# An adaLN transformer block: the FFN weights in serial pieces of 512 KB, issued after the first transposed scores

## The diff under test

SyncE no longer issues the FFN weights at the start. It waits until the first transposed local scores are there (t_done[0], sample 0), issues the FFN pack (606 KB), waits for its landing, and then issues ten pieces of 512 KB, each after the one in front has landed: four of TW1, two of TW2, two of TW2_whole, two of TW1_whole. The waits of the readers count the new number of pieces. On VectorE, the layer-norm statistics of sample 1 move ahead of the expanded keys of sample 0.

```diff
--- before.py
+++ after.py
@@ -235,11 +235,22 @@
             sp.dma_start(attn_in[:, GATES_NEXT:], ins["attn_pack"][:, GATES_NEXT:]).then_inc(attn_loaded, 16)
             for b in range(2, B):
                 sp.dma_start(x_all[:, b], ins["x_rows"][:, b]).then_inc(x_loaded[b], 16)
+            sp.wait_ge(t_done[0], 1)
             sp.dma_start(ffn_in[:], ins["ffn_pack"]).then_inc(ffn_loaded, 16)
-            sp.dma_start(TW1[:], ins["TW1_rows"]).then_inc(tw_loaded, 16)
-            sp.dma_start(TW2[:, 0], ins["TW2_rows"]).then_inc(tw_loaded, 16)
-            sp.dma_start(TW2_whole[:], ins["TW2_whole"]).then_inc(whole_2_loaded, 16)
-            sp.dma_start(TW1_whole[:], ins["TW1_whole"]).then_inc(whole_1_loaded, 16)
+            sp.wait_ge(ffn_loaded, 16)
+            for k in range(PASSES):
+                for t in range(0, BT, 2):
+                    sp.dma_start(TW1[:, k, t:t + 2], ins["TW1_rows"][:, k, t:t + 2]).then_inc(tw_loaded, 16)
+                    sp.wait_ge(tw_loaded, 16 * (2 * k + t // 2 + 1))
+            for t in range(0, BT, 2):
+                sp.dma_start(TW2[:, 0, t:t + 2], ins["TW2_rows"][:, t:t + 2]).then_inc(tw_loaded, 16)
+                sp.wait_ge(tw_loaded, 16 * (2 * PASSES + t // 2 + 1))
+            for e in range(0, EW, 2):
+                sp.dma_start(TW2_whole[:, e:e + 2], ins["TW2_whole"][:, e:e + 2]).then_inc(whole_2_loaded, 16)
+                sp.wait_ge(whole_2_loaded, 16 * (e // 2 + 1))
+            for e in range(0, EW, 2):
+                sp.dma_start(TW1_whole[:, e:e + 2], ins["TW1_whole"][:, e:e + 2]).then_inc(whole_1_loaded, 16)
+                sp.wait_ge(whole_1_loaded, 16 * (e // 2 + 1))
             for b in range(B):
                 sp.wait_ge(o_ready, b + 1)
                 sp.dma_start(out[:, b], x_all[:, b]).then_inc(stored, 16)
@@ -293,7 +304,7 @@
                 pool.wait_ge(g_rows_ready, b + 1)
                 if b == 0:
                     pool.wait_ge(ffn_loaded, 16)
-                    pool.wait_ge(whole_1_loaded, 16)
+                    pool.wait_ge(whole_1_loaded, 16 * (EW // 2))
                 for e in range(EW):
                     n = EW * b + e
                     nc.gpsimd.tensor_tensor(W1_term[:, e % 2], TW1_whole[:, e],
@@ -589,7 +600,7 @@
             def whole_experts_2(b, experts):
 
                 if b == 0:
-                    dve.wait_ge(whole_2_loaded, 16)
+                    dve.wait_ge(whole_2_loaded, 16 * (EW // 2))
                 else:
                     dve.wait_ge(mW2_ready, b)
                 for e in experts:
@@ -631,12 +642,12 @@
             dve.wait_ge(wg_done, 1)
             nc.vector.tensor_copy(wg[:], MB[1][:, 0:2 * H]).then_inc(wg_ready, 1)
             pooled(0)
+            dve.wait_ge(x_loaded[1], 16)
+            statistics(LN1, 1)
             dve.wait_ge(qk_done, 1)
             dve.wait_ge(ones_ready, 1)
             nc.vector.tensor_tensor(KM[:, 0, :, W:KW], bc(TB[0][:, S:2 * S], [P, HG, S], 1), bc(C["head_scale"], [P, HG, S], 2),
                                     ALU.mult).then_inc(km_ready, 1)
-            dve.wait_ge(x_loaded[1], 16)
-            statistics(LN1, 1)
             latent_values(0)
             dve.wait_ge(x_loaded[2], 16)
             statistics(LN1, 2)
@@ -1034,7 +1045,7 @@
 
             def mix_1(b):
                 if b == 0:
-                    pe.wait_ge(tw_loaded, 32)
+                    pe.wait_ge(tw_loaded, 16 * (2 * PASSES + 2))
                     pe.wait_ge(g_rows_ready, 2)
                 else:
                     pe.wait_ge(mW1_ready, b)
```

## What the kernel has to compute

```python
mod = (silu(c) @ wmod).reshape(32, 6, 1, -1)      # sa, ca, ga, sb, cb, gb; gates kept off zero
h = layernorm(x) * (1 + ca) + sa
x = x + ga * attention(h)   # 16 heads, local window of 32, plus 8 latent heads over 64 pooled latents
h = layernorm(x) * (1 + cb) + sb
g = mean_s(relu(h @ gate_w1.T + gate_b1) @ gate_w2.T + gate_b2)   # 8 coefficients for each sample
mW1 = W1 + sum_e g[e] * TW1[e];  mb1 = b1 + g @ Tb1               # TW1: 8 x 512 x 128
mW2 = W2 + sum_e g[e] * TW2[e];  mb2 = b2 + g @ Tb2               # TW2: 8 x 128 x 512
x = x + gb * (gelu(h @ mW1.T + mb1) @ mW2.T + mb2)
```

## The kernel as it stood

| | before |
|---|---|
| time, median of 3 runs | 126.36 us (126.33 to 126.84) |
| time of the profiled execution | 125.31 us |
| its span on the slowest core (core 2) | 123.5 us |
| spans of the other cores | 120.9 to 122.9 us |
| mean granted TensorE clock, core 2 | 0.945 |
| busy: PE, DVE, ACT, POOL | 85%, 63%, 37%, 39% |
| granted clock by fortieths (3.09 us each) | 9999955557999... then 9 to the end |
| DMA busy tenths by fortieths | 3999999991000... then nearly 0 |
| the FFN loads: issue to landing | 9.4 us (606 KB), 15.4 us (2 MB), 18.5 us and a median of 21.6 us (1 MB each) |

### Profiler output for the unedited kernel

One profiled execution on the slowest core, in us unless ns is written; L12 is line 12 of the kernel. 1 busy time (PEld: TensorE's weight loads), 2 busy tenths in 40 slices (PEclk: granted clock), 3 DMA queues, 4 the chain that ended last, 5 costly groups with the idle time before them and its releaser, 6 DMA issues.

```text
span 123.5 us, 4380 instructions; the slowest of 8 cores (120.9 to 123.5 us)
## 1 busy us (share of the span) xinstructions
PE 104.9 (85%) x1893; PEld 68.9 (56%) x1893; DVE 78.3 (63%) x184; ACT 45.9 (37%) x112; POOL 48.7 (39%) x72
## 2 busy tenths in 40 slices
PE   6997129689958989599979898999988999999981
PEld 2365123465646756476847566678753654754550
DVE  0657930408500889904899558998998994694921
ACT  1334502427547004356035431364743016332260
POOL 4304824818860000684000399905999330000000
PEclk9999955557999999999999999999999999999999
DMA  3999999991000000000000000000000001001011
GB/s 96 185 242 307 323 313 329 334 300 42 0 5 0 5 0 3 5 5 3 5 5 0 5 0 5 0 0 5 5 0 0 5 3 42 0 0 48 0 42 42
DMA packets 3043, 8.38 MB, mean 68 GB/s; under 512 B 464, under 2 KB 2256, under 8 KB 2512
## 3 DMA queue, kind: packets, MB, share of 16 engines
q1 hardware_dynamic: 2448, 7.73, 20.3%
q10 hardware_dynamic: 576, 0.37, 1.2%
HBM read 7.58 MB, written 0.52 MB: 66 GB/s over the span
## 4 chain that ended last, share of the span: by engine, by line
PE 73%; DVE 9%; issue 9%; ACT 6%; POOL 1%; POOLq 0%
PE TB L885 7%; PE SC L1025 7%; PE SC L868 6%; PE TB L1065 6%; PE TB L931 6%; PE SC L975 5%; PE SC L1052 4%; DVE W_part L597 4%; PE MB L902 3%; PE TB L825 3%; PE SC L860 2%; PE TB L764 2%; ACT PL L458 2%; PE TB L797 2%; PE MB L821 2%
## 5 line engine op out<-in xcount | busy, mean ns | idle before, releaser
L543 DVE TENSOR_REDUCE mx<-SC 128x8 f32<-128x512 f32 x16 | 10.9, 678 | 5.5 <-PE SC L868 5.5
L280 POOL TENSOR_TENSOR KM<-K_ch,const_in 128x1024 f32<-128x1024 f32 x3 | 5.7, 1893 | 18.1 <-ACT K_ch L361 18.1
L260 POOL TENSOR_TENSOR ve<-mv,eps_row 128x2 f32<-128x2 f32 x8 | 1.6, 195 | 27.4 <-DVE mv L507 27.4
L681 DVE RECIPROCAL lrec<-MB 128x128 f32<-128x128 f32 x4 | 3.8, 958 | 12.8 <-PE MB L902 12.8
L597 DVE SCALAR_TENSOR_TENSOR W_part<-TW_whole,g_rows,W_part 128x512 f32<-128x512 f32 x12 | 11.6, 964 | 0.4
L550 DVE TENSOR_TENSOR SL<-SC,mx 128x512 f32<-128x512 f32 x16 | 11.1, 692 | 0.6
L470 ACT ACTIVATE PT<-TB 128x512 f32<-128x512 f32 x16 | 8.9, 595 | 5.8 <-PE TB L885 5.8
L885 PE MATMUL TB<-const_in,SL 128*128 128x128 f32 x64 | 9.1, 280 | 1.6 <-ACT PL L458 1.3
L1025 PE MATMUL SC<-TW,Gd 128*32 128x512 f32 x80 | 10.4, 598 | 0.0
L868 PE MATMUL SC<-KM,QT 32*32 32x256 f32 x256 | 9.9, 406 | 0.4 <-issue 0.4
L931 PE MATMUL TB<-VBD,PT 128*32 128x36 f32 x480 | 9.6, 246 | 0.0
(11 more groups left out here) (154 smaller groups left out, 213.0 us busy)
## 6 DMA issues: line engine op xcount, KB each, us to landing
TW<-in_TW_rows SPq DMA_DIRECT2D x1, 2048.0 KB, 15.4
TW_whole<-in_TW_whole SPq DMA_DIRECT2D x2, 1024.0 KB, 21.6
TW<-in_TW_rows SPq DMA_DIRECT2D x1, 1024.0 KB, 18.5
ffn_in<-in_ffn_pack SPq DMA_DIRECT2D x1, 606.0 KB, 9.4
x_all<-in_x_rows SPq DMA_DIRECT2D x4, 128.0 KB, 6.7
out_rows<-x_all SPq DMA_DIRECT2D x4, 128.0 KB, 1.7
wmod<-in_L_wmod SPq DMA_DIRECT2D x1, 256.0 KB, 6.4
attn_in<-in_attn_pack SPq DMA_DIRECT2D x1, 225.0 KB, 5.2
```

Source lines behind the costliest of these rows:

```text
L543: nc.vector.tensor_reduce(mx[:, q, :], SC[q][:].rearrange("p (h j) -> p h j", h=8), AX.X, ALU.max).then_inc(mx_ready[q], 1)
```

## A guess before measuring

Where the change acts, the kernel was taken as bound by TensorE's stream of small instructions. The sum was 126.4 - 3.2 - 3.8 + 0.5 + 1.0 = about 120.9 us; the forecast was 120.7 us, range 117.0 to 125.0.

## On the chip

New time over old: 1.018, so slower.

| | before | after |
|---|---|---|
| time, median (and span) of 4 runs each | 126.34 us (125.91 to 126.84) | 129.09 us (128.77 to 130.28) |
| ratio, after to before | | 1.018 (95% interval 1.010 to 1.026) |
| slowest core of the profiled execution | 123.5 us (core 2) | 127.0 us (core 2) |
| fastest core | 120.9 us | 119.2 us |

The account below looks back on a forecast made before the run.

Parts of the forecast that it names:

- The gap at 14 us is a late fetch behind the weights, and goes: TensorE before the second sample's projections, from 13.95 us: 3.85 us of "issue" shrinks to between nothing and 1.4, gaining about 3.2 us.
- The clock stays up in that stage: TensorE after the 3.85 us gap: half clock for ten microseconds goes, halving at most 8.7 us of PE work; gain 3.8 us.
- the gain of the front: Stage from the second sample's first matmuls, freed of weights: about 3.2 us from the gap plus 3.8 us from the clock.
- The earlier layer-norm statistics of sample 1: VectorE's statistics of sample 1, moved earlier: a gain of some tenths at most.
- Fetches beside the weight traffic cost about 1 us in two or three gaps: Instruction fetches in 30 to 71 us meet weight traffic: about 1 us in two or three gaps, entered as +1.0 us.
- GpSimd waits some 7 us for the last piece, and 0.5 us of it reach the end: GpSimd's first product of whole experts begins at 71.0, wanted near 64; slack before the mixed weights leaves a 0.5 us loss.
- The rival that was named: 40 to 70 us: two gaps and fallen clock, or GpSimd's late sums hold the FFN; about 128 us, chance of slower 0.09.

## Afterwards

### Why the prediction was wrong

**Main cause.** The serial weight pieces run beside attention rounds 0 to 2 (the attention of samples 0 to 2), where TensorE works through dense small matmuls and needs new blocks of instructions. The blocks start to arrive late, TensorE stands still for 1.2 to 3.4 us once or twice, and the clock falls to 1.2 GHz in or behind most of these gaps. That the gaps are such waits shows in the traces: 82 gaps of over 1 us in which TensorE waited for no engine, over six kernels and all cores, each ended 1.2 to 1.6 us after a transfer of the instruction queue. With pieces of 32 KB in place of 512 KB and everything else kept (the mixed weights then are wrong), the kernel took 120.13 us beside 125.54 us of the kernel before; the changed kernel took 129.09 us beside 126.34. With the small pieces and two artificial gaps, of 1.99 and about 3 us, in the same two places, it took 128.34 us (one run, beside 127.47 us of the kernel before; the two gaps add up to 4.8 to 5.0 us there and to at most 4.0 in the changed kernel), and with the first gap alone 120.61 us. So the traffic makes the gaps, and two gaps of this kind, with the clock behind them, are enough for the loss.

**The gap at 14 us is a late fetch behind the weights, and goes: right.** It was said to shrink from 3.85 us to between nothing and 1.4. On the slowest core of the changed kernel the second sample's projections start 0.07 us after their input. In the kernel before, the 16 KB transfer of the instruction queue inside this gap began at 15.4 us, took 0.9 us, and TensorE went on at 17.8, 1.5 us after its end.

**The clock stays up in that stage: right on most cores, and the gain of the front was about right.** The sum had 3.2 us for the gap and 3.8 us for the clock, 7.0 in all; the slowest core won 6.05 us up to its first transposed latent scores, and the eight cores 4.5 to 7.6 us (mean 6.1). The 32 score matmuls went from 1.71 to 0.86 us. Two cores still had half clock there, core 2 3.4 us at 20 us and core 5 6.8 us at 19 us, and in all six traces of kernels with the weights deferred it was 13 of 48 cores. The earlier layer-norm statistics of sample 1 came with the same change; no run takes them out, so their part of the gain is not shown.

**Fetches beside the weight traffic cost about 1 us in two or three gaps: the step that failed.** The term was mis-sized by a factor of 6 to 10. Rounds 0 to 2 (from the first transposed latent scores of sample 0 to those of sample 2) grew by 5.8 us on average and by 9.5 us on core 2. On core 2 the two gaps grew from 0.37 and 1.44 to 2.04 and 1.95 us, 2.2 us together; the other 7.3 us are what 17 us of half clock cost (6.8 from 40.7 us, 10.2 from 50.9 us). The sum counted the gaps and left out the clock, although the old gap had just been priced with its clock. In the kernel before, the 1.44 us gap at 50.7 us had no half clock behind it, so that the rows gave no sign of it. With 0.5 us more, and another gap of 2 us some 10 us ahead of it, half clock followed.

**A queue of one piece was taken for harmless.** From the start of the weighted values of sample 0 to the start of the next instruction transfer went 0.5 to 1.3 us before the change, 1.6 to 3.0 us beside serial pieces, and 3.6 to 6.7 us with all pieces issued at once, while the transfer itself stayed at 0.9 to 1.4 us. So one piece in flight is better than eleven loads (131.29 us with all at once), and still delays this fetch by 1 to 2 us. The Trainium skill (DMA: Bandwidth & Descriptors, Queues, rings and completion order) has each DMA engine take turns between its queues packet by packet, a packet being typically 9 to 17 descriptors. By that rule a fetch would wait for about one packet. In this trace a record of the weights is 4,096 bytes and has a median of 0.159 us, and a piece is 128 of them, eight for each of 16 engines. If such a record is a descriptor, which no run here shows, a packet could hold an engine's whole share of a piece, as an estimate 8 x 0.159 = 1.3 us. The added 1 to 2 us beside serial pieces would agree with that; the 3.6 to 6.7 us with all pieces issued at once are longer, and there the measurement decides. Where in the path the fetch waits is open.

The Trainium skill (Runtime: NRT & Kernel Launch, Instruction fetch mechanics) tells of instruction blocks of 16 KiB that a sequencer fetches by a DMA queue of its own, at a cost that is mostly hidden. The trace agrees on the size: 15 transfers of 16,384 bytes on the instruction queue. It does not agree that the cost is hidden here: a gap of 1.44 us shows even with idle DMA engines.

**GpSimd waits some 7 us for the last piece, and 0.5 us of it reach the end: right on six cores, wrong on core 4, one of the two slowest, and on core 5.** A load was put at 3.7 us (medians of the pieces on core 2: 3.7 and 4.2 us) and the end of all eleven at 71 us. Over the cores they took 3.8 to 4.4 us each on average and ended at 71 to 79 us. GpSimd waited 2.6 to 7.5 us on seven cores. On core 4 three pieces took 5 us and more; GpSimd waited 13.0 us, sample 2's layer norm stood behind its sums in GpSimd's order, and TensorE's transpose of the normalized rows waited for it (us in total, times, longest):

```profile
PE MB L971 <- ACT xn L355: 6.4, 1, 6.4
```

Behind this wait core 4 had 6.8 us of half clock. Core 5 had 2.4 us of the same wait; the others none to speak of. With the two pieces that GpSimd needs loaded first, the wait was gone and the kernel still took 128.13 us (ratio 1.009, 1.005 to 1.013), so this is a second cause and not the main one. The changed kernel's ratio was 1.018 (1.010 to 1.026): the difference is 0.9%, but the intervals overlap, and the size is not shown.

**The spread between the cores was left out of the sum.** With 6.1 us won and 5.8 us lost on average, a typical core of the changed kernel is where it was: the median of the eight spans is 122.1 us in place of 122.4. But before, the eight cores spanned 120.9 to 123.5 us, as all had a gap near 14 us, in which TensorE stood still for 2.1 to 4.5 us, and 10 to 14 us of half clock. After, each core draws its own two gaps and its own luck with the last piece: 119.2 to 127.0 us. The time is that of the worst draw: in the five runs of the changed kernel the slowest core was core 4, 2, 5, 2 and 5.

**The rival that was named came true.** Two gaps like the old one with a clock that falls after them, or GpSimd late, at about 128 us: both happened, on different cores, at 129.1 us. (The sum gave 120.9 us and 120.7 was forecast; nothing hangs on the difference.) It had a chance of 0.09, with no reason from a row to hold it so low.

### What to carry to other kernels

A gap of TensorE is to be priced with the clock behind it: here 2.2 us of new gaps brought half clock that cost another 7.3 us. Moving bulk loads away from one dense stretch of small matmuls only helps if they do not land beside another: look where the chain shows "issue", even short, with idle DMA engines, for there a fetch is already just late. For a time set by the slowest of eight cores, ask not only what a change costs on average but whether it replaces a cost that all cores share by one that each draws for itself.

### What the runs showed of the hardware

- A standstill of TensorE of 1.99 us, with the DMA engines at 16 to 25 GB/s (core 2), was followed by 3.4 to 6.8 us of 1.2 GHz on four of eight cores and by none on the other four. A second one of 2.8 to 3.0 us, 7 to 10 us later, was followed by 6.8 or 10.2 us of it on all eight.
- Weight traffic of about 100 to 160 GB/s for 40 us beside TensorE, with no gap longer than 1.8 us, left the clock at 2.4 GHz (core 2 of the kernel with serial pieces from the start). The same core's clock fell for 3.4 us 9 us after the traffic, with no gap of over 0.7 us before it.
- TensorE went on 1.2 to 1.6 us after the end of a transfer of its instruction queue in all 82 gaps of over 1 us that ended with "issue" (six traces, all cores); the transfers in these traces are of 16,384 bytes, most of them of 0.9 to 1.6 us.
- An artificial wait can hide a fetch: on the cores where the clock held after the single standstill, the gap of 1.17 to 1.44 us in round 1 was gone, and round 1 to 2 took 16.1 us in place of 17.2 to 17.8 (on cores 0, 1, 5 and 6). Three of them span 115.0 to 115.9 us; core 1, with 10 us of half clock from 13 us, 117.8 us.
